# First stage of a decoder block: queues in another order, eleven normalisations on another engine

### Which function is being tuned?

```python
x = x + gelu(layernorm(x) @ ((w1.T @ w2.T) * sparse_mask) + b2)
x = x + cross_attention(layernorm(x), ctx)   # q, k with rope; 32 query heads, 8 key heads
x = x + ffn(layernorm(x))                    # tiled weights plus a rank-2 term, silu gate
```

### What was edited?

Every engine's list for the first stage is written out anew. Chunks 4 to 7 get buffers of their own (`first_w`), so that their transfers wait for nothing; the constants and x0, x1 come after chunk 5, and the mask one x block earlier. The context and weight chunks come in another order (first halves of the context, then k and q weights, then the second halves). TensorE transposes x0 and x1 before the last weight product, mixes sequences 0 and 1 together step by step in k, and has four banks for the mixing product in place of two. Projected tiles start one sequence earlier. Normalisations 2 to 7 of the first layer norm and 3 to 7 of the second are done by ScalarE, in two instructions (a shift, then a scaled copy), and VectorE writes one tiny negated mean for each. GpSimd raises variances one at a time but for the first two. The diff, cut:

```diff
+        r3 = ExitStack()
+        first_w = sb(r3, "first_w", [P, CH_A - RING, 512])
+        r3.close()
...
-        early_tiles = {B - 1: [0], B: [1, 2], B + 1: [3, 4], B + 2: [5, 6]}
-        PRE = 4
-        def early_chunks(b):
-            rest, steps = CH0 + CH_EVEN - CH_A - PRE, B + LAG - 1
-            return range(CH_A + PRE + rest * min(b, steps) // steps,
-                         CH_A + PRE + rest * min(b + 1, steps) // steps)
+        early_tiles = {6: [0], 7: [1], 8: [2], 9: [3, 4], 10: [5, 6]}
+        early_order = ([CH_A + 2 * k for k in range(KC)] + [CH0 + e for e in range(TE)]
+                       + [CH_A + 2 * k + 1 for k in range(KC)])
+        def stream_of(c):
+            return early_order[c - CH_A] if CH_A <= c < CH0 + TE else c
...
+        act_norms = [(1, b) for b in range(2, B)] + [(2, b) for b in range(3, B)]
+        dve_norms = [(1, 0), (1, 1), (2, 0), (2, 1), (2, 2)]
+        POWS = 2 * B - 1
+        y_bank = [6, 7, 0, 1]
...
         @block.sync
         def _(sp):
             def load_chunk(c, turn=None, src=None):
-                if c >= RING:
-                    if c - RING < CH_A:
-                        sp.wait_ge(wlo, c - RING + 1)
-                    else:
-                        sp.wait_ge(chunk_lo, at(c - RING - CH_A + 1, RING, turn))
-                sp.dma_start(stg[:, c % RING, :], stream[c] if src is None else src)\
+                if c >= CH_A + RING:
+                    sp.wait_ge(chunk_lo, at(c - RING - CH_A + 1, RING, turn))
+                elif c >= CH_A:
+                    sp.wait_ge(wlo, c - CH_A + 1)
+                sp.dma_start(stg[:, c % RING, :], stream[stream_of(c)] if src is None else src)\
                   .then_inc(in_stg[c % RING], 16)
+            def load_x(b):
+                sp.dma_start(xres[:, b, :], x[b]).then_inc(in_x[b], 16)
...
             for c in range(RING):
                 load_chunk(c)
-            sp.dma_start(cst[:], consts).then_inc(in_cst, 16)
-            for b in range(2):
-                sp.dma_start(xres[:, b, :], x[b]).then_inc(in_x[b], 16)
             for c in range(RING, CH_A):
+                sp.dma_start(chunk_src(c), stream[c]).then_inc(in_w[c - RING], 16)
+                if c == RING + 1:
+                    sp.dma_start(cst[:], consts).then_inc(in_cst, 16)
+                    load_x(0)
+                    load_x(1)
+            sp.dma_start(b2_raw[:], b2).then_inc(in_b2, 16)
+            load_x(2)
+            sp.dma_start(spm[:], spmask.rearrange("(m p) t -> p m t", p=P)).then_inc(in_spm, 16)
+            for b in range(3, 6):
+                load_x(b)
+            for c in range(CH_A, CH_A + RING):
                 load_chunk(c)
-            sp.dma_start(b2_raw[:], b2).then_inc(in_b2, 16)
-            for b in range(2, 4):
-                sp.dma_start(xres[:, b, :], x[b]).then_inc(in_x[b], 16)
-            sp.dma_start(spm[:], spmask.rearrange("(m p) t -> p m t", p=P)).then_inc(in_spm, 16)
-            for b in range(4, B):
-                sp.dma_start(xres[:, b, :], x[b]).then_inc(in_x[b], 16)
+                if c < CH_A + 2:
+                    load_x(c - CH_A + 6)
             sp.dma_start(maskq[:], mask.rearrange("b q k -> q b k")).then_inc(in_mask, 16)
-            for c in range(CH_A, 4 * RING):
+            for c in range(CH_A + RING, 6 * RING):
                 load_chunk(c)
-            with sp.Fori(0, (NCH - 4 * RING) // RING) as turn:
+            with sp.Fori(0, (NCH - 6 * RING) // RING) as turn:
                 for r in range(RING):
-                    place = sp.snap(turn * RING + (4 * RING + r))
-                    load_chunk(4 * RING + r, turn, stream[bass.ds(place, 1)].rearrange("a p n -> (a p) n"))
+                    place = sp.snap(turn * RING + (6 * RING + r))
+                    load_chunk(6 * RING + r, turn, stream[bass.ds(place, 1)].rearrange("a p n -> (a p) n"))
...
+            def mix(b, k):
+                cols = slice(b * S, (b + 1) * S)
+                three(pe, ps[:, y_bank[b % 4], :], xT_h[:, k, cols], xT_l[:, k, cols],
+                      at_h[:, k, :], at_l[:, k, :], k == 0, False)
+            def mix_bias(b):
+                pe.matmul(ps[:, y_bank[b % 4], :], ones[:], b2_s[:], start=False, stop=True).then_inc(ymm, 1)
+            def mix_all(b):
+                pe.wait_ge(tr_lo, place_a[1, b] + 1)
+                if b >= 4:
+                    pe.wait_ge(gel, b - 3)
+                for k in range(KC):
+                    mix(b, k)
+                mix_bias(b)
+            for k in range(KC - 1):
+                weight_product(k)
             pe.wait_ge(in_cst, 16)
             transpose_a(1, 0)
             transpose_a(1, 1)
-            for b in range(B + LAG):
-                if 0 < b and b + 2 < B:
+            weight_product(KC - 1)
+            for k in range(KC):
+                pe.wait_ge(at_lod, k + 1)
+                for b in range(2):
+                    if k == 0:
+                        pe.wait_ge(tr_lo, place_a[1, b] + 1)
+                    mix(b, k)
+                if k == 1:
+                    transpose_a(1, 2)
+            transpose_a(1, 3)
+            pe.wait_ge(b2_lo, 1)
+            pe.wait_ge(b2_rest, 1)
+            mix_bias(0)
+            mix_bias(1)
+            mix_all(2)
+            transpose_a(1, 4)
+            for b in range(3, B + LAG):
+                if b < B:
+                    mix_all(b)
+                if b + 2 < B:
                     transpose_a(1, b + 2)
...
+                transpose_a(2, b - LAG)
                 for t in early_tiles.get(b, []):
                     project(t, None)
...
+            def gelu(b):
+                act.wait_ge(ymm, b + 1)
+                if b >= 2:
+                    act.wait_ge(x1d, b - 1)
+                act.activation(yb[:, b % 2, :], ps[:, y_bank[b % 4], :], ACT.Gelu).then_inc(gel, 1)
+            def apply_norm(dst, ln, b, count):
+                rs_b = rstd[:, ln, b:b + 1]
+                act.activation(shift[:, ln, b:b + 1], nmean[:, ln, b:b + 1], ACT.Copy, scale=rs_b)\
+                   .then_inc(shifted, 1)
+                act.wait_ge(shifted, count)
+                act.activation(dst, xres[:, b, :], ACT.Identity, bias=shift[:, ln, b:b + 1], scale=rs_b)\
+                   .then_inc(xn_act, 1)
+            def norm_a(norm, b):
+                i = place_a[norm, b]
+                act.wait_ge(powd, powers(norm - 1, b))
+                act.wait_ge(tr, i - 1)
+                apply_norm(xn[:, i % 2, :], norm - 1, b, act_norms.index((norm, b)) + 1)
+            def early(*chunks):
+                for c in chunks:
+                    chunk(CH_A + c)
             split_a(1, 0)
             split_a(1, 1)
-            for c in range(CH_A, CH_A + PRE):
-                chunk(c)
...
+            split_at(0)
+            split_at(1)
+            norm_a(1, 2)
+            split_at(2)
+            split_at(3)
+            bias_hi()
+            split_a(1, 2)
+            early(0)
+            norm_a(1, 3)
+            early(1)
+            split_a(1, 3)
+            norm_a(1, 4)
+            gelu(0)
+            norm_a(1, 5)
+            gelu(1)
+            split_a(1, 4)
+            gelu(2)
+            early(2, 3, 4, 5)
+            split_a(1, 5)
+            norm_a(1, 6)
+            split_a(2, 0)
+            gelu(3)
+            gelu(4)
+            split_a(1, 6)
+            norm_a(1, 7)
+            split_a(2, 1)
+            early(6)
+            gelu(5)
+            split_a(1, 7)
+            norm_a(2, 3)
+            split_a(2, 2)
+            norm_a(2, 4)
+            gelu(6)
+            split_a(2, 3)
+            norm_a(2, 5)
+            early(7, 8, 9, 10)
+            gelu(7)
+            split_a(2, 4)
+            norm_a(2, 6)
+            early(11, 12)
+            split_a(2, 5)
+            norm_a(2, 7)
+            early(13)
+            split_a(2, 6)
+            early(14, 15, 16)
+            split_a(2, 7)
+            early(17, 18)
...
+            for c in range(CH_A - 2):
+                weight_lo(c)
+            stats_x(0)
+            stats_x(1)
+            weight_lo(CH_A - 2)
             norm_a(1, 0)
             norm_a(1, 1)
-            for b in range(2, 4):
-                dve.wait_ge(in_x[b], 16)
-                norm_stats(0, b)
+            weight_lo(CH_A - 1)
+            stats_x(2)
+            split_a(1, 0)
+            dve.wait_ge(in_spm, 16)
+            mask_product(0)
+            mask_product(1)
+            split_at(0)
+            split_a(1, 1)
+            split_at(1)
+            mask_product(2)
+            mask_product(3)
+            split_at(2)
+            stats_x(3)
+            split_at(3)
             dve.wait_ge(b2_hi, 1)
             dve.tensor_tensor(b2_s[32:64, :], b2_raw[32:64, :], f(b2_s[32:64, :]), ALU.subtract)\
                .then_inc(b2_lo, 1)
-            dve.wait_ge(in_spm, 16)
-            for m in range(KC):
...
+            split_a(1, 2)
...
```

(291 more changed lines are left out.)

4 lines of the change are left out of this document (removed).

### Where does the old version spend its time?

One profiled execution on the slowest core, in us unless ns is written; L12 is line 12 of the kernel. 1 busy time (PEld: TensorE's weight loads), 2 busy tenths in 40 slices (PEclk: granted clock), 3 DMA queues, 4 the chain that ended last, 5 costly groups with the idle time before them and its releaser, 6 DMA issues. The chain is left out here.

```text
span 721.7 us, 11824 instructions
## 1 busy us (share of the span) xinstructions
PE 701.8 (97%) x3634; PEld 583.6 (81%) x3634; DVE 491.2 (68%) x1294; ACT 308.9 (43%) x917; POOL 353.5 (49%) x300
## 2 busy tenths in 40 slices
PE   8689999999999999999999999999999999999997
PEld 7577888888888888888888888888888887766675
DVE  6977766666666566667666666676666567679956
ACT  5642334343544342434343434343444335975431
POOL 1698534353546243536452425464434243577633
PEclk9999999999999999999999999999999999999999
DMA  8523111111111010101110111021101007000011
GB/s 302 177 87 89 45 31 30 31 44 30 45 45 44 30 29 30 44 29 44 44 53 21 29 30 44 29 52 47 48 16 30 1 1 199 1 1 1 0 59 58
DMA packets 19774, 35.50 MB, mean 49 GB/s; under 512 B 2651, under 2 KB 3931, under 8 KB 19731
## 3 DMA queue, kind: packets, MB, share of 16 engines
q1 hardware_dynamic: 19731, 35.01, 16.2%
HBM read 32.91 MB, written 2.10 MB: 49 GB/s over the span
## 5 line engine op out<-in xcount | busy, mean ns | idle before, releaser
L1258 POOL TENSOR_TENSOR pr<-pr,rc 128x512 f32<-128x512 f32 x64 | 66.6, 1041 | 293.9 <-DVE rc L1082 293.9
L764 ACT CAST pT_h<-ps 128x512 fp32r<-128x512 f32 x64 | 37.5, 585 | 240.9 <-PE ps L532 240.9
L1034 DVE TENSOR_TENSOR pT_l<-ps,pT_h 128x512 fp32r<-128x512 f32 x64 | 44.2, 691 | 104.7 <-ACT pT_h L764 104.6
L258 PE MATMUL ps<-wo_h,o_h 128*128 128x512 f32 x256 | 106.5, 416 | 1.2 <-DVE o_l L1046 1.0
L1229 POOL TENSOR_TENSOR qr<-qr,rot 128x512 f32<-128x512 f32 x80 | 102.6, 1290 | 9.9 <-DVE rot L988 9.9
L258 PE MATMUL ps<-xT_h,wq_h 128*128 128x512 f32 x256 | 104.1, 407 | 0.8 <-DVE rot L988 0.7
L804 ACT ACTIVATE pr<-pr,nmx 128x128 f32<-128x128 f32 x256 | 99.8, 393 | 11.8 <-DVE nmx L1063 11.8
L260 PE MATMUL ps<-xT_h,wq_l 128*128 128x512 f32 x256 | 100.4, 392 | 0.0
L260 PE MATMUL ps<-wo_h,o_l 128*128 128x512 f32 x256 | 100.2, 391 | 0.0
L259 PE MATMUL ps<-wo_l,o_h 128*128 128x512 f32 x256 | 100.2, 391 | 0.0
L259 PE MATMUL ps<-xT_l,wq_h 128*128 128x512 f32 x256 | 99.7, 389 | 0.0
(11 more groups left out here) (156 smaller groups left out, 1514.1 us busy)
## 6 DMA issues: line engine op xcount, KB each, us to landing
stg<-in_stream SPq DMA_DIRECT2D x96, 256.0 KB, 2.7
xres<-in_x SPq DMA_DIRECT2D x8, 256.0 KB, 7.2
out<-ost SPq DMA_DIRECT2D x7, 256.0 KB, 2.0
spm<-in_spmask SPq DMA_DIRECT2D x1, 1024.0 KB, 8.2
g_raw<-in_w1q SPq DMA_DIRECT2D x1, 688.0 KB, 4.6
g_raw<-in_w3q SPq DMA_DIRECT2D x1, 688.0 KB, 7.8
bg_raw<-in_bg_rows SPq DMA_DIRECT2D x1, 516.0 KB, 8.7
bu_raw<-in_bu_rows SPq DMA_DIRECT2D x1, 516.0 KB, 11.2
```

The costliest lines, as they stand in the source:

```text
L258: pe.matmul(dst, a_hi, b_hi, start=first, stop=False)
L1034: dve.tensor_tensor(pT_l[:], ps[:, 4, :], f(pT_h[:]), ALU.subtract).then_inc(pT_lod, 1)
L1258: pool.tensor_tensor(pr[:, n % 2], pr[:, n % 2], rc[:, n % 2, :].rearrange("p (h a) -> p h a", a=1) .to_broadcast([P, HG, P]), ALU.mult).t ...
```

### How long did it take before?

| | |
|---|---|
| median of 3 runs | 723.5 us (722.92 to 723.52) |
| the profiled execution | 723.44 us, span 721.7 us |
| granted TensorE clock | 0.999 |
| PE, PEld busy | 701.8 us (97%), 583.6 us (81%) |
| DVE, ACT, POOL busy | 491.2, 308.9, 353.5 us |

### Did it help?

The kernel now needs 1.5% less time.

The changed kernel takes 712.63 us (712.06 to 712.83, 4 runs) against 723.51 us (722.92 to 723.77, 4 runs): ratio 0.9846, 95% interval 0.9834 to 0.9858, or 10.9 us less. The forecast was 717.5 us, range 714.8 to 721.5 us: the right way, and too little of it.

What follows compares the result with a forecast made beforehand. TensorE was taken to set the end, its first-stage waits, mostly for VectorE, being paid in full. Gains of 3.5, 2.5 and 0.4 us sum to 6.4; less 0.4 for new waits gives 717.5 us, range 714.8 to 721.5.

Steps and rivals of the forecast that it cites:

- The start: Before the second mixing product: mixing begins near 19 us, then paced by VectorE's splits; that product ends 3.5 us earlier.
- The normalisations: First stage: eleven of sixteen leave VectorE for ScalarE, taking 2.5 us of TensorE's 4.8 us of waits for normalised x.
- The sum: First stage: 6.4 us of gains from 3.5, 2.5 and 0.4 us, before 0.4 us is taken off.
- Rope and new waits: First stage: TensorE's 0.9 us of waits for rope products shrink by 0.4 us; 0.4 us is taken off for fresh waits.
- The doubt: GpSimd, full from 30 to 40 us, loses no work; its chunk splits may reach projections late, shrinking the gain.
- The path to 725 us: First stage: fixed order stalls engines, powers queue behind 1.3 us additions; all gain plus 1.5 us lost, 725.0 us; slower: 0.06.

### Why was the prediction too small: right about the start, wrong about what would be left?

The main cause of the 10.9 us is that TensorE, which sets the end, hardly waits for VectorE in the first stage any more. Listed idle time for normalised x fell from 4.8 to 0.3 us, ahead of the first mixing product from 3.0 to 0.5 us, for rope products from 0.9 to 0, and the first attention scores start at 69.12 us in place of 79.51.

**The start: right.** The forecast was that transposes ahead of the last weight product and splits between the mask products let mixing start near 19 us and bring the end of the second mixing product 3.5 us forward. Mixing starts at 18.25, and the last matmul of the second product at 25.49 in place of 28.90: 3.4 us. With the old order of compute at the start put back and TensorE's clock kept up by idle matmuls, the stage is 4.3 us longer. The new order of the first transfers has a part in it: with the old one alone the kernel took 714.27 us, 1.6 us more, and in its profiled execution mixing started at 21.31. The two do not add up, and how the 3.4 us divide between them is open.

**The normalisations: the step that failed.** The forecast took 2.5 us of 4.8 us of waits away and let 2.3 stay, since statistics, power, two steps of ScalarE, transpose and split are a chain. From start to start (see below) 5.1 us of 5.6 went. A chain costs TensorE only where it is started too late, and the longest of these waits was already of that kind. Before 31.14 us TensorE stood for the x of sequence 4. Its statistics, and those of sequence 5, whose power is taken together with it, were there at 27.3 us:

```profile
28.88 0.69 POOL L1223 TENSOR_TENSOR rstd<-vep,cst 128x2 f32<-128x2 f32 x1
```

```profile
28.84 0.69 DVE L914 BATCH_NORM_STATS2 stats<-xres 128x6 f32<-128x512 f32 x1
29.57 0.18 DVE L916 BATCH_NORM_AGGREGATE mv<-stats 128x2 f32<-128x6 f32 x1
29.79 0.15 DVE L920 TENSOR_SCALAR vep<-mv 128x1 f32<-128x1 f32 x1
29.87 0.69 DVE L939 TENSOR_TENSOR xT_l<-ps,xT_h 128x512 fp32r<-128x512 f32 x1
30.48 0.60 DVE L924 TENSOR_SCALAR xn<-xres,mv,rstd 128x512 f32<-128x512 f32 x1
```

GpSimd raised the power only at 28.88, behind four chunk splits, and VectorE normalised it at 30.48, behind the statistics of a later sequence and a split. The new lists start it early: statistics of x4 to x7 and the normalisations of sequences 4 and 5 are done soon after 29 us, when TensorE starts on the mixing product of sequence 3. One wait of 0.34 us stayed.

The forecast also did not ask whose x the waits were for. By the order of TensorE's list, three of the five (before 36.41, 41.04 and 45.72 us) were for sequences 0 to 2 of the second layer norm, whose normalisations stay on VectorE, as is the one wait that is left. The move could help these only by making room. Neither half does it alone. With the eleven normalisations back on VectorE in the new lists the kernel took 718.25 us, VectorE being busy 9.79 of 10 us from 40 to 50 us: the move gives 5.6 us there, by room on a full engine. This room was priced low too, at 0.5 us for a normalisation: the trace has 0.54 us for the shortest of the sixteen and 0.83 us for the median one, and VectorE's busy time fell by 8.0 us. With the move alone in the old lists the kernel took 726.25 us, 2.3 us more than the kernel before beside it, since ScalarE reached a normalisation only behind a gelu that itself waited for TensorE.

**The size of a wait: misread.** The sum took the idle column as the loss. The loss is larger. Before, the bias matmul starts at 28.90 and the transpose behind it at 31.14, 2.24 us later. A matmul of 512 columns that nothing holds up is followed by the next after 0.23 us, so 2.01 us are lost, and the row says 1.85, because a matmul of 0.39 us still counts as busy while the next could have begun. Counted like this from start to start, the five waits for x came to 5.6 us (not 4.8), that ahead of the mixing product to 3.3 (not 3.0), the three for rope to 1.5 (not 0.9): 10.4 us in place of 8.7. The Trainium skill ("Perfetto Trace Analysis", "Tensor Engine Instruction") says that a matmul's end in the profile is computed from its size and not observed; the trace agrees, as each row of 0.39 us overlaps the next by 0.16.

**Rope and new waits.** Forecast 0.4 us less and 0.4 us more. The rope waits vanished, 1.5 us from start to start. Projections now begin one sequence earlier and lie between mixing products, which leaves VectorE more time for each rope; that this is the reason is argued, as no run isolates it. Of new waits between the start and the scores there is one, for a split, 0.25 us before 41.27 and 0.4 us from start to start.

**GpSimd.** The doubt was that a full GpSimd would deliver chunks late. It is full (9.97 of 10 us from 30 to 50, 9.95 and 9.70 in the two stretches behind), and TensorE waits for none of its chunks. VectorE does wait for it, 2.2 us in three waits for a residual sum, but from the first mixing product to the scores no listed wait of TensorE names it. A full engine costs little where what TensorE needs is in time. The path to 725 us, an engine standing in its fixed list for something not needed yet, did not come true in the change; the kernel with the move alone shows the like of it on ScalarE's list.

With the terms as measured from start to start, 3.4 for the start, 5.1 for x (5.6 less 0.5 left), 1.5 for rope, less 0.4 for the new wait, the sum is 9.6 of the 10.4 us of the stage. The forecast had 3.5, 2.5, 0.4 and 0.4 in their places. The remaining 0.8 us are small steps at waits and at changes between kinds of matmuls, not followed further.

### What carries over to other kernels?

Price a wait of TensorE from the start of the matmul before it to the start of the one behind it, less the usual distance of starts, not from the idle column. Moving work to an engine with room is worth what its place in that engine's list allows: put it ahead of whatever waits for the consumer, as here normalisations behind a gelu that waited for TensorE cost more than the move saved. Ask of a chain not how long it is but how early each engine's list lets it start; where all of it can be early, forecast that the wait all but vanishes.

### What did the runs show of the hardware?

A wait on TensorE can cost beyond itself: in waits of 3.9 and 4.3 us the granted clock fell to 1.2 GHz, stayed there for the next 5 us of matmuls, and these started 0.43 us apart. In one of the two kernels it fell again after a further wait of 2.2 us. In the profiled execution of the kernel before, a wait of 3.05 us at the same place left it at 2.4 GHz (1.00 in every stretch). Other executions of that kernel had a mean clock down to 0.993, against 0.999 to 1.0 in every execution of the changed one. Seven of them, at 0.993 or 0.994, took 725.6 us in the mean, the 25 at 0.996 to 0.999 took 724.1 us. So a part of the gain, small beside 10.9 us, may be clock in some executions. With fourteen idle matmuls in the wait the granted clock stayed at 1.00, and the loop some 200 us later had about 2 us of waits that I can't explain.
